# Column-group reads, four more heads made in the recurrence, and a longer head pipeline in a two-layer kernel

## The chip, the cores and the metric

One Trainium2 chip, all 8 NeuronCores, each with the same program on its own two of 16 sequences; the cores exchange nothing. The time is that of the slowest core on the device, in microseconds.

## The reference

The first layer is a recurrent block with 32 heads of 16 channels, in fp32; the second is cross attention, twice, with 16 heads of 128, and an MLP:

```
xa = ln(x); sx = previous token of xa - xa
mixes  = xa + sx * (stack + tanh((xa + sx*maa_x) @ W1) @ W2)        # five of them
w = exp(-exp(decay + tanh(xw @ td1) @ td2));  r, k, v = projections;  g = silu(xg @ Wg.T)
scan over 128 tokens, per head:  a = k v^T;  out = r . (u*a + s);  s = a + w*s
x1 = x + (groupnorm(out) * g) @ Wo.T;   x2 = x1 + sigmoid(..@Wfr.T) * (relu(..@Wfk.T)^2 @ Wfv.T)
for i in 1, 2:                                   # keys and values come from ctx alone
    q = ln(x) @ wq + bq;  keys = ctx @ wk + bk;  values = ctx @ wv + bv   (one bias key and value more)
    x = x + softmax(q . keys / sqrt(128)) @ values @ wo + bo
x = x + gelu(ln(x) @ w_fc1 + b_fc1) @ w_fc2 + b_fc2
```

The 32 cross-attention heads are numbered 0 to 31 through both layers. Their keys and values depend on ctx alone, so they can be made at any time before their head.

## The kernel before

Activations lie with 512 channels as four slices of 128 partitions, and 256 tokens (two sequences of 128) as columns. Every engine runs one list of instructions, written out by hand and tied by semaphores; nothing is reordered.

**Precision.** Early work multiplies whole fp32 operands, which the trace shows as two passes of TensorE per product. From the attention on, weights and activations are split into a high and a low fp32r part; a product is three one-pass matmuls. ScalarE makes the high part (L301, `split_high`), VectorE the low (L306, `split_low`), one unit of 128 x 1024 weights at a time, at the steps that `split_steps` plans.

**Weights.** All weights stream in units of 512 KB from the SP queue. The first 32 (`EARLY`) land in the `whole` and `raw` buffers and are used as they are; the 64 after (`UNITS`) go to one of ten `raw` homes by their number modulo 10, each as soon as the last user of the unit ten before is done (`wait_user`). 22 early loads stand ahead of the recurrence; `LOAD_BESIDE` places one after each of the pairs 5 to 14, `UNIT_BESIDE` two units beside pairs 20 and 26.

**Recurrence.** The state has 16 slots j per head. Work goes by 32 pairs of slots (`NP`; 8 per slice of 128 channels). For a pair, the SP queue reads the values of its two slots back from DRAM (`v_home`), repeated over 16 partitions (L574, a ring of four). VectorE then multiplies keys by them (`inflow_pair`, L746), scans two slots over tokens (`scan_pair`, L756) and weighs with r (`weigh_pair`, L764); its loop issues the multiplication of pair p, the scans of p-1 and the weighing of p-2. A scan waits until TensorE has read the pair four before. TensorE sums over slots by multiplying with selections of 0 and 1 (`sel_r`, L1052), two full products per pair, and puts between them the gate's products and the keys and values of heads 3 to 11 (`early_key` L405, `early_value` L421, bias pass L420), spread evenly by `RECUR_PRODUCTS`. ScalarE evicts keys and values, and sets the first column of each inflow (`set_first`, L619) after waiting for earlier scans. VectorE adds the own term (`own_term`, L771) and subtracts the mean of a head's 16 channels (`gn_center`, L775), which TensorE forms (L938); TensorE sums squares over heads (L942, 128 rows x 32 columns). Heads 0 to 2 are made before the recurrence, 12 to 15 behind it between the group norm's and the second norm's steps, so NE = 16 are made in whole fp32.

**Attention.** TensorE's list for head g is: query of g (L1343), transposes of the probabilities of g-1 (L1369), output product of g-2 (L1397), scores of g (L1360), context of g-1 (L1379), then the halves of keys or values (`make_halves`, L374 and L390) that `spread_halves` gives to that head. ScalarE evicts the query, evicts the transposed probabilities of g-1, takes the exponents of g (L1169, L1171), makes the high part of the context of g-1 (L1183) and splits a unit. VectorE splits the low part of a unit, takes the maximum of g (L1247, L1251), normalises (L1257 to L1262), and makes the low part of the context of g-1 (L310). Between the layers stands a turn: the last outputs, the addition to x, mean (L1436), variance (L1443), square root (L1204), reciprocal and the new h. Heads 16 and 17 are made in turn 0, 18 to 22 in layer 1, 23 to 25 in turn 1, 26 to 31 in layer 2. Turn 2 has no halves; `keep_clock` issues products of zeros there (L1414). The MLP has 16 steps with a Gelu (L1236).

Of the kernel before, what the change touches and what calls it, by code (L numbers as in the profile page):

```python
# [17 lines left out]
P = 128  # L18
# [18 lines left out]
JQ = 4  # L37
NJ = RS // JQ
# [23 lines left out]
NE = 16  # L62
PRE_SLOTS = 12
RECUR_HEADS = range(3, 12)
MADE_IN = (range(18, 23), range(26, HEADS))
# [6 lines left out]
def in_turn(heads, *counts):  # L72

    halves, at = whole(heads), 0
    for n in counts:
# [5 lines left out]
           (((16, 17), (0, 0, 0, 0, 2, 6)), ((23, 24, 25), (1, 1, 2, 1, 2, 5)), ((), (0,) * 6))]  # L81
# [16 lines left out]
EARLY = ([(("k", 0), 3, 0), (("v", 0), 3, 1), (("k", 1), 9, 0)] + [(("r", W_V, half), 6, half) for half in range(2)]  # L98
         + [(("v", 1), 9, 1)] + [(("r", n, half), slot, half) for n, slot in ((W_K, 5), (W_R, 7), (W_G, 8)) for half in range(2)]
         + [((kind, pair), pair - 2, half) for pair in range(2, 5) for half, kind in enumerate("kv")]  # L100
         + [(("r", W_O, half), 4, half) for half in range(2)]
         + [(("k", 5), 3, 0), (("v", 5), 3, 1)]
         + [(("r", n, half), slot, half) for n, slot in ((W_FR, 6), (W_FK, 5), (W_FV, 7)) for half in range(2)]
         + [(("k", 6), 8, 0), (("v", 6), 8, 1), (("k", 7), 9, 0), (("v", 7), 9, 1)])
# [22 lines left out]
def weight_units():  # L127

    first, last = {}, {}
    for n, ((kind, number), halves) in enumerate(STEPS):  # L130
# [6 lines left out]
        for unit in used:  # L137
            first.setdefault(unit, n)
            last[unit] = n
            if kind == "head" and unit[0] == "qo":  # L140
                last[unit] = min(n + 2, STEP_AT[("turn", number // H + 1)])
            elif kind == "mlp":
                last[unit] = n + 1
# [4 lines left out]
UNIT_AT = {unit: n for n, unit in enumerate(UNITS)}  # L148


def split_steps():
# [4 lines left out]
    for n, unit in enumerate(UNITS):  # L156
# [6 lines left out]
        if n >= RING:  # L163
            free = LAST_STEP[UNITS[n - RING]] + 1
# [20 lines left out]
def weights_and_keys(nc, sb, sem, psum, w_in):  # L185
# [21 lines left out]
    k_bias = sb("k_bias", [P, HEADS])  # L207
    v_bias = sb("v_bias", [P, 2 * K], F32R)
# [30 lines left out]
    col_ready, sel_ready, k_bias_set = sem("col_ready"), sem("pair_sel_ready"), sem("k_bias_set")  # L239
    w_hi = sem("w_hi")  # L240
# [38 lines left out]

    def load_early(sp, n):  # L280
# [5 lines left out]
    def wait_raw(eng, n):  # L286

        eng.wait_ge(raw_loaded[n % RING], 16 * (n // RING + 1 + SLOT_LOADS[n % RING]))

    def load_unit(sp, n):  # L290
        if n >= RING:
            wait_user(sp, UNITS[n - RING])
        else:
            for unit in [u for u, slot, _ in EARLY if slot == n][-2:]:
                wait_user(sp, unit)
        sp.dma_start(raw[n % RING][:, :], w_in[len(EARLY) + n]).then_inc(raw_loaded[n % RING], 16)

    def split_high(act, kind, number):
        for n in HIGH_AT.get((kind, number), ()):
            wait_raw(act, n)  # L300
            nc.scalar.activation(w_high[n % RING][:, :], raw[n % RING][:, :], ACT.Copy).then_inc(w_hi, 1)  # L301

    def split_low(dve, kind, number):
        for n in LOW_AT.get((kind, number), ()):
            dve.wait_ge(w_hi, n + 1)
            nc.vector.tensor_tensor(w_low[n % RING][:, :], raw[n % RING][:, :], w_high[n % RING][:, :].bitcast(F32),  # L306
# [53 lines left out]
    def parts(unit):  # L360
        return w[UNIT_AT[unit] % RING]
# [64 lines left out]
    def wait_banks(pe, heads):  # L426
# [10 lines left out]
                  o_mm=o_mm, og=og, parts=parts, place_keys=place_keys, prepare_biases=prepare_biases, proj_mm=proj_mm,  # L437
# [6 lines left out]
def recurrent_programs(nc, s, psum, sb, early_sb, sem, ins, v_home):  # L444
# [4 lines left out]
    ones_e, ones_head, mean_head = const[:, 0, :], const[:, 1, :], const[:, 2, :]  # L449

    vec = sb("vec", [P, NVEC, C])
    heads = sb("heads", [P, C * RH + E])
# [13 lines left out]
    mix1 = early_sb("mix1", [P, C, 5 * DM])  # L466
    mix2 = early_sb("mix2", [P, E])
    mix2g = early_sb("mix2g", [DM, E])
    td1 = early_sb("td1", [P, C, DD])
    td2 = early_sb("td2", [DD, E])  # L470
    sel_r = early_sb("sel_r", [P, RS, P])
    v_rep = [early_sb(f"v_rep{i}", [P, 2, N]) for i in range(REP_RING)]
# [24 lines left out]
    og_sq, og_std = k_t, r_t[0:RH, 0, :]  # L497
# [1133 lines left out]
```

## Time and profile before

| | |
|---|---|
| median of 3 runs (lowest, highest) | 484.01 us (483.69, 486.53) |
| profiled execution | 482.48 us |
| its span on the slowest core (core 4); fastest core | 480.6 us; 471.9 us |
| TensorE matmul, weight load | 446.1 us (93%), 395.2 us (82%) |
| VectorE, ScalarE, GpSimd | 295.9 us, 211.8 us, 0.3 us |
| granted TensorE clock of the cores | 0.977 to 0.989 |
| DMA | 64.11 MB, 133 GB/s |

The page divides the span of the slowest core by engine. The stages can be told from the lines: the first norm and mixes to 79.5 us, the recurrence to 161.5, group norm and feed-forward to 211, turn 0 to 225, the first attention layer to 313, turn 1 to 326, the second to 412, turn 2 to 431, then the MLP. A wait is idle time of an engine with the releaser that ended it. "Granted clock" is the share of TensorE's full clock in a stretch; 1.00 is 2.4 GHz, and a window that lies partly at the lower level, 1.2 GHz, shows a value between. Matmuls are pipelined, so the time from one start to the next, not a matmul's own duration, is what it costs.

### The profile page before, as it was taken

Reading aid. Unit: us, or ns where it says so; the run is one execution under the profiler, and the core shown is the slowest. Engines: PE = TensorE matmul, PEld = TensorE weight load, DVE = VectorE, ACT = ScalarE, POOL = GpSimd, SP = SyncE. Lnnn points to the kernel's source line nnn. Section 1 sums busy time; section 2 is a strip of 40 time slices with the busy share of each in tenths; the row PEclk is TensorE's granted clock in tenths of the full one; section 3 lists DMA queues with packets and bytes.
Section 4 is the critical chain, followed back from the end, with each engine's and each line's share of the span. In section 5 each row is a group of like instructions: output and inputs, shape, how many; then the busy total and the mean of one; then the engine's idle time right before and its main releaser. Section 6 shows DMA issues by size and latency. Waiting matters only on the chain.

```text
span 480.6 us, 7419 instructions; the slowest of 8 cores (471.9 to 480.6 us)
## 1 busy us (share of the span) xinstructions
PE 446.1 (93%) x2802; PEld 395.2 (82%) x2802; DVE 295.9 (62%) x575; ACT 211.8 (44%) x517; POOL 0.3 (0%) x5
## 2 busy tenths in 40 slices
PE   6999999759988999999999999898999998889996
PEld 4867888547766688888999999886999998879996
DVE  3642288569999448445666666585576764366553
ACT  1523213001112236516566567656576655266661
POOL 0000000000000000000000000000000000000000
PEclk8898999889999999999999999999999999899999
DMA  7999656874543000152135163160363426204301
GB/s 196 321 322 326 197 135 147 217 200 160 153 152 117 1 12 34 44 176 87 45 124 185 45 221 131 64 213 30 89 217 90 165 100 213 94 2 136 129 0 45
DMA packets 20962, 64.11 MB, mean 133 GB/s; under 512 B 2368, under 2 KB 3264, under 8 KB 20800
## 3 DMA queue, kind: packets, MB, share of 16 engines
q1 hardware_dynamic: 20928, 63.65, 42.0%
q8 instruction: 23, 0.38, 0.3%
q14 instruction: 11, 0.09, 0.1%
HBM read 62.59 MB, written 1.05 MB: 132 GB/s over the span
## 4 chain that ended last, share of the span: by engine, by line
PE 71%; DVE 13%; DMA 7%; ACT 4%; issue 3%; SPq 0%; DVEq 0%; ACTq 0%
PE psum L1397 15%; PE psum L1343 12%; PE psum L909 10%; DMA r_v_rep<-v_home 6%; PE psum L390 4%; PE psum L374 3%; PE psum L1360 3%; PE psum L405 3%; PE psum L421 3%; PE psum L1379 3%; DVE r_sx L756 2%; PE psum L1369 2%; PE psum L918 2%; DVE r_m L756 2%; PE psum L927 2%
## 5 line engine op out<-in xcount | busy, mean ns | idle before, releaser
L306 DVE TENSOR_TENSOR w_lo<-raw,w_hi 128x1024 fp32r<-128x1024 f32 x64 | 77.0, 1218 | 6.2 <-ACT w_hi L301 5.2
L301 ACT ACTIVATE w_hi<-raw 128x1024 fp32r<-128x1024 f32 x64 | 66.0, 1058 | 3.5 <-DMA raw<-in_weights 3.5
L1397 PE MATMUL psum<-a_c_hi,w_hi 128*128 128x256 f32 x192 | 56.5, 294 | 6.5 <-DVE a_c_lo L310 4.6
L1343 PE MATMUL psum<-a_h_hi,w_hi 128*128 128x256 f32 x192 | 55.1, 287 | 1.9 <-DVE a_h_lo L310 1.5
L1397 PE MATMUL psum<-a_c_hi,w_lo 128*128 128x256 f32 x192 | 54.1, 282 | 0.0
L1397 PE MATMUL psum<-a_c_lo,w_hi 128*128 128x256 f32 x192 | 54.0, 281 | 0.0
L1343 PE MATMUL psum<-a_h_hi,w_lo 128*128 128x256 f32 x192 | 53.8, 280 | 0.0
L1343 PE MATMUL psum<-a_h_lo,w_hi 128*128 128x256 f32 x192 | 53.8, 280 | 0.0
L1169 ACT ACTIVATE a_prob<-psum,a_neg_max 128x128 f32<-128x128 f32 x64 | 22.9, 363 | 54.1 <-DVE a_neg_max L1251 54.1
L1397 PEld LDWEIGHTS psum<-a_c_hi,w_hi 128*128 128x128 f32 x192 | 36.3, 189 | 10.1 <-issue 10.1
L1343 PEld LDWEIGHTS psum<-a_h_hi,w_hi 128*128 128x128 f32 x192 | 36.2, 189 | 4.2 <-DVE a_h_lo L310 2.5
L405 PE MATMUL psum<-r_ctx,whole 128*128 128x256 f32 x128 | 34.1, 395 | 2.9 <-ACT k L347 2.7
L1397 PEld LDWEIGHTS psum<-a_c_lo,w_hi 128*128 128x128 f32 x192 | 36.2, 189 | 0.0
L1343 PEld LDWEIGHTS psum<-a_h_lo,w_hi 128*128 128x128 f32 x192 | 36.2, 189 | 0.0
L1343 PEld LDWEIGHTS psum<-a_h_hi,w_lo 128*128 128x128 f32 x192 | 36.2, 188 | 0.0
L1397 PEld LDWEIGHTS psum<-a_c_hi,w_lo 128*128 128x128 f32 x192 | 36.2, 188 | 0.0
L421 PE MATMUL psum<-raw,r_ctx 128*128 128x256 f32 x128 | 33.0, 388 | 0.0
L405 PEld LDWEIGHTS psum<-r_ctx,whole 128*128 128x128 f32 x128 | 24.4, 195 | 8.7 <-issue 5.5
L746 DVE TENSOR_TENSOR r_inflow<-r_k_t,r_v_rep 128x508 f32<-128x508 f32 x32 | 21.5, 678 | 11.0 <-DMA r_v_rep<-v_home 10.9
L1247 DVE TENSOR_REDUCE a_row_max<-psum 128x2 f32<-128x256 f32 x32 | 13.5, 422 | 22.8 <-PE psum L1360 22.7
L421 PEld LDWEIGHTS psum<-raw,r_ctx 128*128 128x128 f32 x128 | 23.5, 194 | 3.5 <-issue 0.8
L619 ACT ACTIVATE r_inflow<-r_small 128x8 f32<-128x8 f32 x16 | 3.3, 213 | 51.8 <-DVE r_m L756 31.5
(177 smaller groups left out, 934.4 us busy)
## 6 DMA issues: line engine op xcount, KB each, us to landing
raw<-in_weights SPq DMA_DIRECT2D x80, 512.0 KB, 4.4
whole<-in_weights SPq DMA_DIRECT2D x16, 512.0 KB, 16.2
r_v_rep<-v_home SPq DMA_DIRECT2D x32, 256.0 KB
r_sel_r<-in_sel_r SPq DMA_DIRECT2D x1, 1024.0 KB, 19.9
x<-in_x SPq DMA_DIRECT2D x1, 512.0 KB, 6.3
r_ctx<-in_ctx SPq DMA_DIRECT2D x1, 512.0 KB, 6.9
out<-x SPq DMA_DIRECT2D x2, 256.0 KB, 2.1
v_home<-r_gate SPq DMA_DIRECT2D x1, 384.0 KB, 4.8
```

What stands on the lines that cost most here:

```text
L301: nc.scalar.activation(w_high[n % RING][:, :], raw[n % RING][:, :], ACT.Copy).then_inc(w_hi, 1)
L306: nc.vector.tensor_tensor(w_low[n % RING][:, :], raw[n % RING][:, :], w_high[n % RING][:, :].bitcast(F32), ALU.subtract).then_inc(w_lo, 1)
L374: mm = nc.tensor.matmul(K_B, wp[a][:, off + c * P:off + c * P + P], kv[b][:, c, :], start=c == 0 and i == 0, stop=c == C - 1 and i == len( ...
L390: mm = nc.tensor.matmul(V_B, kv[b][:, c, s * L:s * L + L], wp[a][:, c * 2 * K:c * 2 * K + 2 * K], start=False, stop=c == C - 1 and i == le ...
L405: mm = nc.tensor.matmul(K_B, early(unit)[:, off:off + P], ctx[:, c, :], start=c == 0, stop=c == C - 1)
L421: mm = nc.tensor.matmul(V_B, ctx[:, c, s * L:s * L + L], early(unit)[:, c * 2 * K:c * 2 * K + 2 * K], start=False, stop=c == C - 1)
L746: nc.vector.tensor_tensor(pair_of(inflow, p)[:, :, :, 1:L], seqs(k_t, c)[:, :, 0:L - 1].unsqueeze(1).broadcast_to([P, 2, GB, L - 1]), v_re ...
L756: scan = nc.vector.tensor_tensor_scan(pair_of(states, p)[:, j, :], decay[:, p // PC, :, :].rearrange("p b t -> p (b t)"), pair_of(inflow, ...
L909: mm = nc.tensor.matmul(banks[c], s.early(unit)[:, off:off + P], inputs[n][:, kc, :], start=kc == 0, stop=kc == C - 1)
L1169: nc.scalar.activation(prob[b2][:, b, :], S_B[:, b * L:b * L + L], ACT.Exp, scale=SCALE, bias=neg_max[b2][:, b:b + 1], accum_out=row_sum[b ...
L1343: mm = nc.tensor.matmul(dst, wp[a][:, off + c * P:off + c * P + P], src[b][:, c, :], start=c == 0 and i == 0, stop=c == C - 1 and i == len ...
L1397: mm = nc.tensor.matmul(out_bank(c), wp[a][:, PIECE + c * P:PIECE + c * P + P], src[b][:, :], start=False, stop=last and c % 2 == 1 and i ...
```

## The change

- **Reads.** A head's channels are stored in another order within each slice (`order`: slot modulo 4 first), by permuting the columns of Wv and Wg, the rows of Wo and the group norm's vectors on the host. The four slots of a quad then sum into four quarters of 32 output partitions. The reads of two pairs are four products of 128 rows x 32 columns with the same `sel_r` slice, issued together at every second step; `sel_r` shrinks from 1 MB to 64 KB. Values are stored to `v_home` in four transfers instead of two, through a rearranged view.
- **Heads.** `RECUR_HEADS` goes from 3..11 to 3..15; 16 to 19 are made behind the recurrence; 20 and 21 in turn 0, 22 to 25 in layer 1, 26 to 28 in turn 1, 29 to 31 in layer 2. So 36 early loads and 60 units. The recurrence's products are spread from step 2 on to step 34.
- **Own term and mean.** The own term is added by an identity product into the read bank, and a centring matrix (identity minus same/16) gives the centred values at once; ScalarE copies both out and squares. `own_term` and `gn_center` leave VectorE. The sum of squares goes to a quarter of partitions per slice, and the spreading product reads 32 rows from there.
- **First columns** are set by GpSimd instead of ScalarE.
- **Loads** beside the recurrence: one per second pair, pairs 3 to 25.
- **Tables.** `prepare_table` runs a function on one element, so that the table load stands earlier in ScalarE's list.
- **Attention order.** The context comes one head later (g-2, behind the scores), the output one behind that (g-3), the halves move from the end of the head to just behind the query. ScalarE makes the high part of the context ahead of the exponents, VectorE the low part between maximum and normalising. The turns take three outputs and two contexts.
- **Homes.** A unit goes to the home that comes free first, instead of by its number modulo 10.

```diff
-NE = 16
-PRE_SLOTS = 12
-RECUR_HEADS = range(3, 12)
-MADE_IN = (range(18, 23), range(26, HEADS))
+NE = 20
+PRE_SLOTS = 18
+RECUR_HEADS = range(3, 16)
+MADE_IN = (range(22, 26), range(29, HEADS))
-LOAD_BESIDE = {5 + i: PACED + i for i in range(len(EARLY) - PACED)}
-UNIT_BESIDE = {20: 0, 26: 1}
+LOAD_BESIDE = {3 + 2 * i: PACED + i for i in range(12)}
+UNIT_BESIDE = {27: 0, 29: 1}
...
+def homes():
+    home, tenant = [], {}
+    for n, unit in enumerate(UNITS):
+        slot = n if n < RING else min(tenant, key=lambda i: (LAST_STEP[UNITS[tenant[i]]], tenant[i]))
+        home.append((slot, tenant.get(slot), 1 + sum(at == slot for at, *_ in home)))
+        tenant[slot] = n
+    return home
...
+    def prepare_table(act, function):
+        act.wait_ge(words_cleared, 1)
+        nc.scalar.activation(idle_words[:, 1:2], idle_words[:, 0:1], function)
...
-    RECUR_PRODUCTS = [C * (3 + 2 * len(RECUR_HEADS)) * p // NP for p in range(NP + 1)]
+    PRODUCTS = C * (3 + 2 * len(RECUR_HEADS))
+    RECUR_PRODUCTS = [min(PRODUCTS, PRODUCTS * max(p - AHEAD, 0) // NP) for p in range(NP + READ_LAG + 1)]
...
+        pool.wait_ge(small_loaded, 16)
+        pool.wait_ge(td_mm, 1)
+        for u in range(NU):
+            c, q = divmod(u, NJ)
+            if u >= 2:
+                pool.wait_ge(scanned, (u - 1) * 2)
+            nc.gpsimd.tensor_copy(inflow[u % 2][:, :, :, 0], state0[:, c, q * JQ:q * JQ + JQ, :]).then_inc(first_set, 1)
...
-                for j in range(2):
-                    mm = nc.tensor.matmul(READ_B[c % 2], sel_r[:, 2 * q + j, :], pair_of(states, p - READ_LAG)[:, j, :],
-                                          start=q == 0 and j == 0, stop=q == PC - 1 and j == 1)
-                mm.then_inc(read_mm, 1)
+                if q == 1:
+                    pe.wait_ge(diag_ready, c + 1)
+                    nc.tensor.matmul(READ_B[c % 2], s.ident, og[:, c, :], start=False, stop=False)
+                for b in range(JQ):
+                    mm = nc.tensor.matmul(READ_B[c % 2][b * QUAD:b * QUAD + QUAD, :], sel_r[:, q, :],
+                                          pair_of(states, p - READ_LAG - 1 + b // 2)[:, b % 2, :],
+                                          start=q == 0, stop=q == NJ - 1)
+                mm.then_inc(read_mm, 2)
...
         def head(g):                      # TensorE
             query(g)
+            make_halves(halves_made(g))
+            if g % H == 0:
+                open_sums(g // H)
+            if g % H >= 3:
+                output(g - 3)
             if g % H:
                 turn_probs(g - 1)
-            else:
-                open_sums(g // H)
-            if g % H >= 2:
-                output(g - 2)
             score(g)
-            if g % H:
-                context(g - 1)
-            make_halves(halves_made(g))
+            if g % H >= 2:
+                context(g - 2)
```

## Rows read from the trace of the kernel before

**Rows 1.** Busy time by stage: us, then each engine, granted clock, DMA share, GB/s
```profile
79.50:161.50 82.00, 68.37 (x286) 53.05 (x285) 68.10 (x117) 11.25 (x35) 0.00 (x0) 0.96 0.56 160
161.50:211.00 49.50, 49.50 (x230) 42.48 (x229) 27.20 (x52) 20.41 (x38) 0.00 (x0) 1.00 0.11 34
```

**Rows 2.** Waits of 79.5 to 161.5 us: engine and line, releaser, us, times, longest
```profile
DVE r_inflow L746 <- DMA r_v_rep<-v_home: 10.9, 8, 2.5
PE psum L420 <- ACT v L355: 4.6, 3, 2.3
```

**Rows 3.** Busy time in windows of 5 us, same columns
```profile
80.00:85.00 5.00, 5.00 (x25) 4.43 (x24) 2.93 (x5) 0.95 (x3) 0.00 (x0) 1.00 0.99 258
95.00:100.00 5.00, 2.70 (x9) 1.47 (x7) 3.47 (x7) 0.14 (x2) 0.00 (x0) 0.82 0.86 192
```

**Rows 4.** Timeline of the recurrence: start, us, engine, line, operation
```profile
71.83 1.03 PE L976 MATMUL psum<-r_m,whole 128*128 128x256 f32 x4
72.70 1.27 DVE L746 TENSOR_TENSOR r_inflow<-r_k_t,r_v_rep 128x508 f32<-128x508 f32 x2
116.55 0.68 DVE L746 TENSOR_TENSOR r_inflow<-r_k_t,r_v_rep 128x508 f32<-128x508 f32 x1
118.92 0.68 DVE L746 TENSOR_TENSOR r_inflow<-r_k_t,r_v_rep 128x508 f32<-128x508 f32 x1
119.70 1.03 PE L1052 MATMUL psum<-r_m,r_sel_r 128*128 128x256 f32 x4
120.65 0.62 PE L942 MATMUL psum<-r_k_t,r_heads 128*32 128x256 f32 x2
121.20 1.56 PE L421 MATMUL psum<-raw,r_ctx 128*128 128x256 f32 x6
153.34 0.67 DVE L746 TENSOR_TENSOR r_inflow<-r_k_t,r_v_rep 128x508 f32<-128x508 f32 x1
156.89 1.26 DVE L764 TENSOR_TENSOR r_m<-r_m,r_r_t 128x512 f32<-128x512 f32 x2
159.21 1.13 PE L1052 MATMUL psum<-r_m,r_sel_r 128*128 128x256 f32 x4
```

**Rows 5.** The chain that ended last: start, us, what
```profile
161.55 1.73 PE psum L405 x8
418.34 1.99 PE psum L1436 x8
```

**Rows 6.** Timeline of TensorE in heads 3 and 4 of the first layer
```profile
236.12 0.28 PE L1343 MATMUL psum<-a_h_hi,w_hi 128*128 128x256 f32 x1
237.53 0.38 PE L1369 MATMUL psum<-const,a_prob 128*128 128x128 f32 x2
239.99 0.36 PE L374 MATMUL psum<-kv_hi,w_hi 128*128 128x256 f32 x1
240.78 0.28 PE L1343 MATMUL psum<-a_h_hi,w_hi 128*128 128x256 f32 x1
242.29 0.44 PE L1369 MATMUL psum<-const,a_prob 128*128 128x128 f32 x2
245.09 0.36 PE L374 MATMUL psum<-kv_hi,w_hi 128*128 128x256 f32 x1
```

**Rows 7.** Scoring matmuls of either layer: ns min/median/max, first and last start
```profile
L1360 PE MATMUL psum<-k,a_q x64: 272/275/377, 224.8 to 303.0; 128*128 128x128 f32 x64
L1360 PE MATMUL psum<-k,a_q x64: 272/275/377, 325.8 to 406.1; 128*128 128x128 f32 x64
```

**Rows 8.** Split group of the page; timelines at 400 and 430 us
```profile
L306 DVE TENSOR_TENSOR w_lo<-raw,w_hi 128x1024 fp32r<-128x1024 f32 x64 | 77.0, 1218 | 6.2 <-ACT w_hi L301 5.2
400.95 0.42 DVE L1247 TENSOR_REDUCE a_row_max<-psum 128x2 f32<-128x256 f32 x1 [0.82 <-PE psum L1360]
402.94 0.42 DVE L1262 TENSOR_TENSOR a_prob<-a_prob,a_inv 128x256 f32<-128x256 f32 x1
430.26 1.28 ACT L1236 ACT_TABLE_LOAD   x1
```

More of the change, by code:

```diff
@@ L140, in weight_units @@
             if kind == "head" and unit[0] == "qo":
-                last[unit] = min(n + 2, STEP_AT[("turn", number // H + 1)])
+                last[unit] = min(n + 3, STEP_AT[("turn", number // H + 1)])
             elif kind == "mlp":
@@ L464, in recurrent_programs @@
     og = s.og
-    mix1 = early_sb("mix1", [P, C, 5 * DM])
+    with ExitStack() as stack:
+        mix1, td1, td2 = [stack.enter_context(nc.sbuf_tensor(name, shape, F32)) for name, shape in
+                          (("r_mix1", [P, C, 5 * DM]), ("r_td1", [P, C, DD]), ("r_td2", [DD, E]))]
+    v_rep = [early_sb(f"v_rep{i}", [P, 2, N]) for i in range(REP_RING)]
     mix2 = early_sb("mix2", [P, E])
     mix2g = early_sb("mix2g", [DM, E])
[L469 to L472, printed above, removed]
+    sel_r = early_sb("sel_r", [P, NJ, QUAD])
     xa = early_sb("xa", [P, C, GB, L + 1])
@@ L515, in recurrent_programs @@
     mix_const_loaded, sel_loaded = sem("mix_const_loaded"), sem("sel_loaded")
-    v_stored = [sem(f"v_stored{i}") for i in range(2)]
+    v_stored = [sem(f"v_stored{i}") for i in range(C)]
     v_repeated = [sem(f"v_repeated{i}") for i in range(REP_RING)]
@@ L599, in sync @@
             s.load_early(sp, n)
-        for part, (first, last) in enumerate(((0, 1), (1, C))):
-            sp.wait_ge(proj_out, C + last)
-            sp.dma_start(v_home[first:last, :, :].rearrange("c p t -> p c t"), v_t[:, first:last, :]
-                         ).then_inc(v_stored[part], 16)
+        for c in range(C):
+            sp.wait_ge(proj_out, C + c + 1)
+            sp.dma_start(v_home[c, :, :].rearrange("(n b) t -> b n t", b=JQ), v_t[:, c, :]).then_inc(v_stored[c], 16)
         for p in range(NP):
@@ L1040, in tensor @@
         for p in range(NP + READ_LAG):
-            if p < NP:
-                for n in range(RECUR_PRODUCTS[p], RECUR_PRODUCTS[p + 1]):
-                    early_product(n)
-            if p >= READ_LAG:
-                c, q = divmod(p - READ_LAG, PC)
-                if p == READ_LAG:
+            for n in range(RECUR_PRODUCTS[p], RECUR_PRODUCTS[p + 1]):
+                early_product(n)
+            if p >= READ_LAG and (p - READ_LAG) % 2:
+                c, q = divmod((p - READ_LAG) // 2, NJ)
+                if p == READ_LAG + 1:
                     pe.wait_ge(proj_out, 4 * C)
@@ L1072, in tensor @@
         for c in range(C):
-            nc.tensor.matmul(BB[c], heads[0:RH, C * RH + c * P:C * RH + c * P + P], og_std, start=True, stop=True
+            rows = slice(c * RH, c * RH + RH)
+            nc.tensor.matmul(BB[c], heads[rows, RH:RH + P], og_std[rows, :], start=True, stop=True
                              ).then_inc(gn_spread, 1)
         for c in range(C):
-            s.early_value(pe, 13, ctx, c)
+            s.early_value(pe, 17, ctx, c)
         pe.wait_ge(gn_normed, C)
@@ L1198, in turn @@
                 keys_out(behind_output)
+            s.prepare_table(act, ACT.Sqrt)
+            s.split_high(act, "turn", n)
             for c in range(0, C, 2):
@@ L1213, in turn @@
                 nc.scalar.activation(h[0][:, c, :], cen[:, c, :], ACT.Identity, bias=vec[:, n, 1, c:c + 1]).then_inc(h_hi, 1)
+            s.prepare_table(act, ACT.Exp if n < ATT else ACT.Gelu)
         def head(g):
@@ L1418, in turn @@
             make_halves(ahead)
+            if n == ATT:
+                keep_clock(6)
             if n:
-                output(n * H - 2)
-                if n == ATT:
-                    keep_clock(6)
+                output(n * H - 3)
+                context(n * H - 2)
                 turn_probs(n * H - 1)
@@ L1425, in turn @@
                 if n == ATT:
[L1426 removed]
+                    keep_clock(6)
+                output(n * H - 2)
                 context(n * H - 1)
```

191 lines of the change are left out of this document (98 added, 93 removed).

## The prediction

> **What bounds the kernel now.** I read the busy times by stage first. From 161.5 to 211 us TensorE is busy for the whole stretch; from 79.5 to 161.5 us, the recurrence, it is busy 68.4 of 82.0 us and VectorE 68.1 [rows 1]. So the recurrence has something else on its path. The waits of that stretch name it: VectorE waits 10.9 us for the repeated values, and TensorE 4.6 us for ScalarE's evictions of values [rows 2]. In five-microsecond windows the DMA engines are 0.99 busy at 80 us; at 95 us they move 192 GB/s at 0.86 and TensorE's granted clock is 0.82, part of that window at the lower level because TensorE had waited [rows 3]. The timeline then gives prices: free of DMA waits, VectorE's turn for one pair of slots takes 2.37 us (116.55 to 118.92) [rows 4].
>
> In the attention layers the timeline shows two kinds of head. Head 3, behind two halves of a head's values, goes from query to query in 4.66 us (236.12 to 240.78), of which the last 0.79 is the half of a key behind it; so a head alone is 3.87. Head 4 with the same work takes 5.10: 0.10 late at its transposes and 0.34 more before its last product (242.29 to 245.09, against 237.53 to 239.99) [rows 6]. A loop from scores through maximum, exponent, probabilities and the low half of the context back to TensorE thus asks about 5.1 us per head: a head with fewer halves would be no shorter today. Scoring runs from 224.8 to 303.0 and from 325.8 to 406.1 us: 78.2 and 80.3 us for 15 steps each [rows 7].
>
> **The reads (recurrence).** Today 64 reads of 128 columns, two per pair of slots. One fp32 product is two passes, and four products take 1.73 us, 0.433 each [rows 5]; 64 are 27.7 us. After, there are also 64, in 16 groups of four, each 32 columns wide into its own quarter of the output partitions. Nothing in this trace runs two such products at once. Bounds: no overlap, 1.73 us a group; full overlap, 0.43. A narrow product exists (the variance, 128x32): it takes 0.55 us to the next product, where a wide one takes 0.43, and the product ahead of it loses about 0.08 [rows 4]; so each group pays 0.2 for changing the shape, both ways. I take the middle. Matmuls start in program order, and the two passes of a product use the same quarter: only the second pass of one can run beside the first of the next. That makes five pass times of 0.216 instead of eight, 1.08, plus 0.2.
>
> The Trainium skill, "TensorEngine Tiling (Array Packing)", Theoretical Speedup, gives up to four times for 32 columns; by it a group is 0.43 plus 0.2, the first bound. The Trainium skill's "TensorE: Matmul & The Clock Gate", Part 3, says against this change that a weight load runs beside a matmul only where their row groups differ, and all four reads use all rows.
>
> **The heads moved.** Four more heads' keys and values are made in the recurrence, in whole fp32: eight products and a bias pass each, 3.7 us (8 x 0.433 plus about 0.25). They leave the layers, where each is four halves of 0.79.
> TensorE in the recurrence after: gates 12 x 0.433 = 5.2; 13 heads x 3.7 = 48.1; four identity products that add the own term, 1.7; means and variances 3; reads 16 x 1.28 = 20.5: 78.5 us. It begins at 71.8 [rows 4], so it is through at 150.3. VectorE needs for 30 pairs from 72.7 on 29 x 2.37 + 4.8 (the time from the last start of line 746, 153.3, to the last weighing, 158.15) = 73.5: 146.2 [rows 4]. The eight additions and subtractions of the own term and the mean leave it (each reads one bank, 0.42 us in [rows 8]); they are not in the 2.37. TensorE is now the later one, by four microseconds; with 1.5 us for waits between the two the reads end at 152. Today they end at 160.1 (159.21 plus four passes) [rows 4]. **Gain 8 us.**
>
> DMA: one weight load of 512 KB per two pairs instead of per pair, so 1.05 MB per two pairs. At 258 GB/s that is 4.1 us, under VectorE's 4.74; at the 192 GB/s of the worst stretch 5.5, 0.35 us per pair over 24 pairs, 8 us late on VectorE's 146, so 154 [rows 3]. I take no delay beyond TensorE's, since the ring is four pairs deep and the backlog of 80 us comes from loads with every pair. Four stores of the values, 128 KB each, stand on the SP queue where two stood, one issue more each and less data ahead of them, as sel_r shrinks from 1 MB to 64 KB: nothing. First columns are set by GpSimd, which waits for a scan finished more than a pair's weighing (0.66 us) ahead of use: hidden, and worth less than 1 us if it is slow. ScalarE then no longer sits in that wait, which removes TensorE's 4.6 us [rows 2]; they are inside the sum.
>
> **Norm and feed-forward.** TensorE is dense, so the square-root table fetched ahead and the shorter wait give nothing; the four spreading products on 32 rows each may overlap, 8 passes to 5: **0.6**.
>
> **Attention, layer 1.** Work between first and last scoring, today: 15 x 3.87, less the output that head 1 lacks (1.5) = 56.5, plus 20 halves, 16.2 (values are 0.82): 72.7 of 78.2 [rows 7], 5.5 of stalls. After: outputs and contexts come one head later, so another 1.9 moves into the turn; 16 halves, 13.0: 67.6. The loop now has output, halves and query between scoring and transposes, 3.3 us or more, against 2.6 to 3.0 us for maximum, exponent, probabilities [rows 8]. VectorE's round with one weight split (1.22) behind them is about 4.2, below 4.66 [rows 8]. Stalls 2.5, mostly in the first two heads and where two units are split in one head. 70.1. The turn, 22.8 us from 303.0 to 325.8 now, gets the 1.9 and loses a wait for the low context, but the split of weights stands ahead of that context on VectorE: between +1.9 and -0.1, I take 0.8. **Gain 7.3.**
> **Layer 2.** Today 56.5 + 24 halves (19.4) = 75.9 of 80.3. After 54.6 + 12 halves (9.7) + 4 of stalls, as three heads have no half: 68.3. **Gain 12.0.**
> **Turns.** From the last scoring, 406.1, to the mean, 418.3 [rows 5, 7], 12.2 us go. After: three outputs 4.5, three contexts 1.1, transposes 0.1, 20 fillers of 0.12, two waits for the low context and one for the sums added, 0.75 each: 10.4, so **1.8**. The square-root table of turns 0 and 1 lies beside the variance's products for most of its 1.28 us [rows 8]: between nothing and 1.28 each, I take 0.35, **0.7**. All tables ahead of that lie under a dense TensorE. The Gelu table, 1.28 us, stands before the first Gelu while TensorE waits [rows 8]: **1.2**. The free homes for weights only keep loads two heads ahead of their splits; nothing waits for such loads today, and nothing after.
>
> Sum: 8 + 0.6 + 7.3 + 12.0 + 1.8 + 0.7 + 1.2 = 31.6. The profiled execution took 482.5 us (span 480.6 and 1.9 around): 450.9. The median is 1.5 above it: **452 us.**
>
> **Rivals.**
> *Reads one after another.* TensorE's recurrence is 78.5 + 16 x 0.65 = 89, ending at 161 to 163: no gain there, none in the spreading: 452 + 10.5, **463**. For it: no overlap in the trace. Chance 0.18.
> *Weight loads exposed.* If the 0.12 us that a narrow product takes over a wide one is its weight load left bare, and is paid by each of 64, that is 7.7 us more than the serial case: **471**. Against it: it is the only narrow product there, so its two changes of shape explain it as well. Chance 0.03. The Trainium skill's "TensorE: Matmul & The Clock Gate", Part 3, would make it so.
> *All four at once.* Groups of 0.63: TensorE needs 68 us, VectorE sets the end at 147 to 148.5: 4 earlier: **448**. The Trainium skill's "TensorEngine Tiling (Array Packing)" would make it so. Chance 0.17.
> *The loop stays the floor.* If heads still take 5.1 us, the layers take 76.5 each: gains of 1.7 and 3.8 less the turn's 0.8, in place of 19.3: **466**. For it: VectorE now does the low context ahead of the probabilities. Chance 0.15.
> *DMA sets the recurrence*, 155 with its tail: **455**. Chance 0.05.
> *Slower.* On ScalarE the context of head g-2 now stands ahead of the exponent of head g, and it comes behind the scores on TensorE. If a head's small work falls in series, it is 2.6 us from scores to probabilities (400.95 to 403.36 and 0.2 before it), two splits of weights at 1.22 and two readings of the context at 0.42: 5.9 us [rows 8], against 5.28 now (158.5 us for 30 steps [rows 7]). That is 30 x 0.6 = 18 lost, where the rest gains 12: **490**. It decides from 5.7 us per head. Against it: the two engines run beside each other now, in heads of 4.66 us [rows 6]. Chance 0.03.
> *It does nothing*: the heads moved are hidden nowhere and the loops hold; within 1%. Chance 0.03.
> The forecast itself keeps 0.36.
>
> **Numbers.** 452. The range takes in the quick end (448 less 4 for layers without stalls) and the loop's 466: 443 to 467, leaving out less than 2 in 10. A measurement of this kernel tells about 1% from no change. Faster by over 1%: all but the last two, 0.94; same 0.03; slower 0.03.
>
> **What would show it.** The last read at about 152 us, with TensorE busy nearly all of the recurrence and VectorE waiting for reads. The starts within a group of four reads: 0.22 us apart by pairs for the forecast, 0.43 serial, near 0 for the rival. The wait for repeated values under 3 us. Scoring to scoring 4.7 us per head, 70 and 68 us per layer, no wait for the low context in a layer. If the heads stay at 5.1 us, the step on the loop is wrong; if the reads end at 160, that on overlap.

## The result: 457.0 us, 5.7% less

The changed kernel takes 456.99 us (456.24 to 458.97) against 484.51 us; the ratio is 0.943 (95% interval 0.939 to 0.948). The forecast was 452 us, range 443 to 467. The profiled execution took 457.63 us; its slowest core is again core 4, with a span of 455.8 us, 24.8 less than before.

The next table cuts core 4's span at the same places in both profiles, by the first or last start of a line, with the median of the eight cores behind it. The last column is what the prediction's sum said, the 0.7 us for the square-root tables divided between the turns and the 0.8 us of the turn taken out of layer 1.

| stage | before, core 4 (median) | after, core 4 (median) | change, core 4 | forecast |
|---|---|---|---|---|
| to VectorE's first multiplication (`inflow_pair`) | 63.5 (61.4) | 66.5 (65.3) | +3.0 | 0 |
| from there to the last read | 96.5 (92.8) | 84.1 (83.9) | -12.4 | -8 |
| to Wo's first product | 11.4 (11.4) | 12.2 (12.5) | +0.8 | -0.6 |
| feed-forward, turn 0, to the first scoring | 53.4 (53.4) | 56.5 (55.9) | +3.1 | -0.35 |
| layer 1, first to last scoring | 78.2 (78.2) | 70.0 (70.0) | -8.2 | -8.1 |
| turn 1 | 22.8 (22.8) | 24.6 (24.6) | +1.8 | +0.45 |
| layer 2 | 80.3 (80.4) | 68.5 (68.6) | -11.8 | -12.0 |
| last scoring to the mean of turn 2 | 12.2 (11.5) | 10.7 (10.7) | -1.5 | -1.8 |
| from there to the end | 62.3 (62.3) | 62.7 (62.8) | +0.4 | -1.2 |

In eight of the twelve profiles taken for the experiments one half of the chip, cores 0 to 3 or 4 to 7, had a lower granted clock than the other; there the stages are read from the four cores of the other half, which are named.

### The profile page after: what moved, and what is told of

It reads as the page before. It is cut to its first block, busy times and chain, and to the rows that moved or that the text cites. A ratio compares the mean times of both kernels' runs of the same rounds, so it can differ in the third digit from the quotient of the medians.

```text
span 455.8 us, 7374 instructions; the slowest of 8 cores (446.3 to 455.8 us)
## 1 busy us (share of the span) xinstructions
PE 429.6 (94%) x2776; PEld 374.7 (82%) x2776; DVE 290.1 (64%) x559; ACT 213.3 (47%) x518; POOL 19.2 (4%) x22
## 4 chain that ended last, share of the span: by engine, by line
PE 70%; DVE 14%; DMA 8%; ACT 5%; issue 2%; SPq 0%; DVEq 0%; ACTq 0%
PE psum L1428 14%; PE psum L1374 12%; PE psum L933 11%; DMA r_v_rep<-v_home 6%; PE psum L434 3%; PE psum L1391 3%; PE psum L1410 3%; PE psum L403 3%; PE psum L450 3%; PE psum L419 3%; PE psum L942 2%; PE psum L951 2%; DVE r_inflow L788 2%; DVE r_m L798 2%; DVE r_sx L798 2%
## 5 line engine op out<-in xcount | busy, mean ns | idle before, releaser
L335 DVE TENSOR_TENSOR w_lo<-raw,w_hi 128x1024 fp32r<-128x1024 f32 x60 | 72.6, 1220 | 5.7 <-ACT w_hi L329 3.4
L329 ACT ACTIVATE w_hi<-raw 128x1024 fp32r<-128x1024 f32 x60 | 62.3, 1054 | 0.0
L1374 PE MATMUL psum<-a_h_hi,w_hi 128*128 128x256 f32 x192 | 57.5, 299 | 1.9 <-DVE a_h_lo L339 1.3
L434 PE MATMUL psum<-r_ctx,whole 128*128 128x256 f32 x160 | 41.9, 396 | 0.0
L450 PE MATMUL psum<-raw,r_ctx 128*128 128x256 f32 x160 | 40.8, 392 | 0.0
L434 PEld LDWEIGHTS psum<-r_ctx,whole 128*128 128x128 f32 x160 | 30.4, 196 | 9.0 <-issue 5.0
L450 PEld LDWEIGHTS psum<-raw,r_ctx 128*128 128x128 f32 x160 | 29.2, 195 | 6.2 <-issue 2.8
L376 ACT ACTIVATE k<-psum,k_bias 128x256 f32<-128x256 f32 x32 | 15.1, 470 | 34.2 <-PE psum L434 32.9
L842 DVE SCALAR_TENSOR_TENSOR r_m<-psum,r_vec,r_sx 128x256 f32<-128x256 f32 x20 | 8.5, 480 | 28.8 <-PE psum L951 22.7
L1210 ACT ACTIVATE a_c_hi<-psum,cols 128x256 fp32r<-128x256 f32 x32 | 15.2, 474 | 22.7 <-PE psum L1410 22.7
## 6 DMA issues: line engine op xcount, KB each, us to landing
whole<-in_weights SPq DMA_DIRECT2D x18, 512.0 KB, 11.4
```

The lines of the kernel that those rows point to most:

```text
L329: nc.scalar.activation(w_high[slot][:, :], raw[slot][:, :], ACT.Copy).then_inc(w_hi, 1)
L335: nc.vector.tensor_tensor(w_low[slot][:, :], raw[slot][:, :], w_high[slot][:, :].bitcast(F32), ALU.subtract).then_inc(w_lo, 1)
L376: nc.scalar.activation(k_s[u][:, :], K_B, ACT.Identity, bias=k_bias[:, u:u + 1]).then_inc(k_out, 1)
L434: mm = nc.tensor.matmul(K_B, early(unit)[:, off:off + P], ctx[:, c, :], start=c == 0, stop=c == C - 1)
L450: mm = nc.tensor.matmul(V_B, ctx[:, c, s * L:s * L + L], early(unit)[:, c * 2 * K:c * 2 * K + 2 * K], start=False, stop=c == C - 1)
L1210: nc.scalar.activation(c_s[g % 2][0][:, :], CTX_B, ACT.Identity, bias=v_gone[:, g:g + 1]).then_inc(c_hi, 1)
```

## The profile after

Busy time of the recurrence (us, then PE, PEld, DVE, ACT, POOL, granted clock, DMA share, GB/s):

```profile
81.00:151.50 70.50, 63.65 (x366) 44.41 (x365) 66.26 (x112) 15.90 (x38) 17.31 (x13) 1.00 0.74 211
```

VectorE is busy 66.26 of 70.5 us, TensorE 63.65. Before, both were at 68 of 82 us [rows 1]. VectorE is now nearly full and TensorE has some room, where the forecast had it the other way round. The waits say the same, here of 79.5 to 160 us:

```profile
PE psum L1077 <- DVE r_sx L806: 4.2, 4, 1.9
DVE r_inflow L788 <- DMA r_v_rep<-v_home: 2.2, 3, 1.3
PE psum L1077 <- DVE r_m L806: 1.3, 1, 1.3
```

VectorE's wait for repeated values fell from 10.9 us [rows 2] to 2.2, TensorE's for ScalarE's values is gone, and TensorE's reads now wait 5.5 us for the weighing. The timeline of TensorE shows groups of four reads (L1077), eight passes each:

```profile
89.13 0.59 PE L434 MATMUL psum<-r_ctx,whole 128*128 128x256 f32 x2
89.66 0.64 PE L1077 MATMUL psum<-r_sx,r_sel_r 128*32 128x256 f32 x8
90.22 1.56 PE L434 MATMUL psum<-r_ctx,whole 128*128 128x256 f32 x6
...
148.00 0.64 PE L1077 MATMUL psum<-r_sx,r_sel_r 128*32 128x256 f32 x8 [1.90 <-DVE r_sx L806]
148.47 0.59 PE L966 MATMUL psum<-r_k_t,r_heads 128*32 128x256 f32 x2
150.37 0.71 PE L1077 MATMUL psum<-r_m,r_sel_r 128*32 128x256 f32 x8 [1.30 <-DVE r_m L806]
151.56 1.22 PE L962 MATMUL psum<-r_og,const 128*128 128x256 f32 x2 [0.48 <-ACT r_og L658]
```

From a group's start to the next product are 0.57 us (89.66 to 90.22); four full products took 1.73 [rows 5]. Within the group of 89.66 the trace has the starts of four passes within 0.02 us and those of the other four from 0.24 to 0.26 us behind the first: the four products run beside each other. In the last rows TensorE waits 1.90 and 1.30 us for the last weighings. The granted clock of 150 to 155 us is 0.66, partly at the lower level, behind these waits; core 6 with almost the same waits (1.43 and 1.30 us) kept 1.00. The last group ends at 151.1 us, and 0.48 us more go for a copy by ScalarE.

The layers, by the scoring matmuls' first and last start:

```profile
L1391 PE MATMUL psum<-k,a_q x64: 272/275/377, 219.3 to 289.3; 128*128 128x128 f32 x64
L1391 PE MATMUL psum<-k,a_q x64: 275/275/377, 313.9 to 382.4; 128*128 128x128 f32 x64
```

78.2 and 80.3 us [rows 7] have become 70.0 and 68.5. A head with one half now mostly goes from scoring to scoring in 4.65 to 4.77 us (255.20 to 259.87, L1391), with TensorE's products without a gap:

```profile
254.98 0.38 PE L1400 MATMUL psum<-const,a_prob 128*128 128x128 f32 x2
255.20 0.61 PE L1391 MATMUL psum<-k,a_q 128*128 128x128 f32 x4
255.64 0.61 PE L1410 MATMUL psum<-a_p,v 128*128 128x128 f32 x4
256.01 0.36 PE L1374 MATMUL psum<-a_h_hi,w_hi 128*128 128x256 f32 x1
...
259.65 0.38 PE L1400 MATMUL psum<-const,a_prob 128*128 128x128 f32 x2
259.87 0.71 PE L1391 MATMUL psum<-k,a_q 128*128 128x128 f32 x4
```

The extra 3 us of the first stage and of the feed-forward go with the clock. These are windows of the kernel before, then of the changed one, same columns as above:

```profile
20.00:40.00 20.00, 20.00 (x86) 13.79 (x85) 9.60 (x20) 7.63 (x18) 0.00 (x0) 1.00 1.01 329
185.00:190.00 5.00, 5.00 (x26) 4.41 (x25) 4.53 (x11) 2.95 (x7) 0.00 (x0) 1.00 0.01 2
```

```profile
20.00:40.00 20.00, 20.00 (x67) 12.90 (x66) 8.95 (x18) 3.37 (x9) 0.00 (x0) 0.75 1.00 329
185.00:190.00 5.00, 5.00 (x21) 4.24 (x20) 3.02 (x6) 2.86 (x6) 0.00 (x0) 0.81 0.12 28
194.00:199.00 5.00, 5.00 (x21) 4.24 (x20) 0.00 (x0) 3.02 (x6) 0.00 (x0) 0.81 0.24 76
```

TensorE is busy the whole of each window, but 86 matmuls became 67, and 26 became 21, at a granted clock of 0.75 and 0.81 instead of 1.00. From 184 to 199 us the clock is 0.81 in every window, even in windows of 1 us. So this value is no mixture of full clock and the lower level within a window, as the note on the clock ahead of the prediction would have it.

## The experiments

"Recurrence" is VectorE's first multiplication to the last read, as in the table. Where a span is given, compare it with 444.2 to 448.8 us, the changed kernel's on cores 4 to 7 of its second profile. In the edits "..." stands for lines or words left out.

**All reads into one quarter.**

```
-... READ_B[c % 2][b * QUAD:b * QUAD + QUAD, :], ... start=q == 0, stop=q == NJ - 1)
+... READ_B[c % 2][0:QUAD, :], ... start=q == 0 and b == 0, stop=q == NJ - 1 and b == JQ - 1)
```

> All 64 narrow reads go into the first 32 output partitions (the own term too), so that the four of a group cannot lie in four quarters; the sums of the other quarters are left out. Everything else is the changed kernel. Theory (four reads in four quarters run at once, a group of four costs 0.57 us as in the trace of the changed kernel): one behind the other a group costs 1.7 to 1.9 us, 16 groups 18 to 21 us more on TensorE; about 6 us of that falls into TensorE's waits for VectorE in the recurrence, so first to last read 69.4 grows to 81 to 85 us and the kernel is at 469 to 473 us. Rival (a narrow read is cheap by its size, the quarters do nothing): group 0.6 us, time 457 us.

Measured on cores 0 to 3: recurrence 96.4 us, first to last read 81.9, spans 457.6 to 460.6. Core 1's timeline:

```profile
90.00 1.91 PE L1077 MATMUL psum<-r_m,r_sel_r 128*32 128x256 f32 x8
91.85 1.99 PE L434 MATMUL psum<-r_ctx,whole 128*128 128x256 f32 x8
```

and its busy time from first to last read:

```profile
73.60:155.50 81.90, 81.90 (x365) 54.12 (x365) 67.00 (x112) 15.61 (x37) 14.31 (x13) 1.00 0.59 181
```

The same products take 1.85 us a group, eight passes of 0.217 and 0.11 for the shape. In four quarters they take 0.57: the four run at once, and with thirteen heads' products beside them that is worth 12.5 us of recurrence. TensorE is busy all of 81.9 us, as the prediction's serial rival had it. The Trainium skill, "TensorEngine Tiling (Array Packing)", Theoretical Speedup, says up to four times where the small dimension is 32 or less. The trace agrees: 1.85 to 0.57 us is 3.2 times.

**The order of the attention of before**, in the changed kernel: `context(g - 1)`, `output(g - 2)`, `make_halves` at the end of `head`, and the same on ScalarE and VectorE.

> The changed kernel with the order of the attention of before in all three lists (context one head behind, output two, halves at the end of the head), and its turns. Theory (the loop of the old order asks about 5.1 us of a head whatever its halves): layers of 76.5 us each instead of 70.0 and 68.6, turn 1 1.8 us shorter: time 457 + 6.5 + 7.9 - 1.8 = 469.6. Rival (the layers shrank because they have fewer halves): layers at 71 and 69 us, time 456.

Measured on cores 0 to 3: 76.5 to 76.6 us for layer 1 and 76.0 to 76.1 for layer 2, spans 459.1 to 466.3. The first theory's 76.5 holds: with the old order the four and twelve halves taken away give 1.7 and 4.3 us, with the new one 8.2 and 11.8. (Turn 1 was 23.3 to 24.8, not 1.8 shorter on all cores.)

**The old distribution of heads**, in the changed kernel. First with the loads' places kept:

```
-NE = 20
+NE = 16
...
-RECUR_HEADS = range(3, 16)
-MADE_IN = (range(22, 26), range(29, HEADS))
+RECUR_HEADS = range(3, 12)
+MADE_IN = (range(18, 23), range(26, HEADS))
...
-LOAD_BESIDE = {3 + 2 * i: PACED + i for i in range(12)}
+LOAD_BESIDE = {3 + 2 * i: PACED + i for i in range(10)}
```

> The changed kernel, but only heads 0 to 11 before the end of the recurrence, 12 to 15 behind it, 16 to 31 from halves at the places of the kernel before (20 halves in layer 1, 24 in layer 2). Theory (VectorE sets the recurrence, so the four heads' 14.8 us of TensorE ride there for nothing, and in the layers a half costs its own 0.79 us): first to last read stays at 68 to 69.5 us; layer 1 70.0 + 4 x 0.79 = 73.2, layer 2 68.5 + 12 x 0.79 = 78; time 457 + 12.5 = 469.5. Rival (TensorE sets the recurrence): reads 60 us or less and the time only 1 to 4 us over the changed kernel.

Measured on cores 0 to 3, at a mean granted clock of 0.95 to 0.96: first to last read 85.7 to 89.8 us, where both theories had less. The spans of these cores, 479.3 to 486.1 us, are no shorter than those of the kernel before beside it on the same four cores (472.5 to 480.6), and the median of six executions is 502.4 us against its 493.3: with this edit nothing is left of the gain. On core 1, from first to last read, VectorE waits for repeated values four times, up to 13.6 us, and the SP queue itself waits for products of TensorE that free a weight's home:

```profile
DVE r_inflow L788 <- DMA r_v_rep<-v_home: 21.3, 4, 13.6
SPq L292 <- PE psum L450: 23.5, 2, 17.7
```

So a load whose home is still in use stands on the queue, and the repeated values stand behind it. By the lists, fewer products beside the pairs make those that free the homes later. With the loads put later:

```
-LOAD_BESIDE = {3 + 2 * i: PACED + i for i in range(12)}
-UNIT_BESIDE = {27: 0, 29: 1}
+LOAD_BESIDE = {p: PACED + i for i, p in enumerate((3, 5, 7, 9, 11, 13, 21, 23, 28, 30))}
+UNIT_BESIDE = {}
```

> Head distribution of the kernel before in the changed kernel again, now with the loads beside the recurrence placed later (pairs 3 to 13 for the first six, then 21, 23, 28, 30; no unit beside it), so that the SP queue never stands in front of a home still in use. Theory (VectorE sets the recurrence, the four moved heads lay in TensorE's idle time; the first try lost 19 us in the reads because the SP queue waited for a home and the repeated values behind it came late): first to last read 68 to 70 us. Rival (fewer products beside it make the recurrence longer or shorter by themselves): over 74 or under 66 us. Layer 2 as in the first try, 84 us, of which about 5.5 are waits for the low part of weights.

Measured on all cores: 471.0 us (two executions); first to last read 67.8 to 69.7 us, recurrence 80.8 (median) against 83.9; 72.2 us for layer 1, 84.3 for layer 2. The first theory holds nearly: the four heads, 14.8 us of TensorE, cost 3 us there at most (the loads' places differ too). This is core 0 from first to last read, VectorE busy 67.46 of 67.8 us and TensorE 52.79, so that VectorE's own work is what sets the recurrence here:

```profile
76.70:144.50 67.80, 52.79 (x306) 34.52 (x305) 67.46 (x115) 12.40 (x30) 21.16 (x13) 0.97 0.60 176
```

Layer 2 lost 15.7 us, 9.5 of them the twelve halves, 5 the wait of a value's first product for the low part of its weights, the rest not divided:

```profile
PE psum L416 <- DVE w_lo L335: 5.0, 2, 2.5
```

Beside the run with the old order this shows that order and heads have to change together. With the old heads the new order brings layer 1 from 78.2 to 72.2 us, but makes layer 2 longer, 84.3 for 80.4; with the old order the new heads bring 1.7 and 4.3 us; together they bring 8.2 and 11.8.

**The own term on VectorE**: `own_term` and a copy of the centred values put back into its loop, no identity product.

> The changed kernel with the own term added by VectorE, and the centred values copied out by VectorE, as eight operations of 0.42 us in its loop; no identity product. Theory (VectorE sets the recurrence): first to last read longer by 6 to 8 x 0.42 = 2.5 to 3.4 us, time 460. Rival (TensorE or the transfers set it): under 1 us, time 457.

Measured on cores 0 to 3: recurrence 83.2 to 84.9 us, as without, spans 445.5 to 449.6. The rival's number held, and the theory's 2.5 to 3.4 us did not come. Both rows are core 1, first to last read, the undo first, then the changed kernel:

```profile
72.80:141.50 68.70, 61.53 (x354) 42.99 (x357) 67.80 (x118) 13.49 (x31) 18.45 (x13) 1.00 0.74 215
```

```profile
75.50:144.10 68.60, 63.48 (x366) 44.36 (x365) 66.39 (x112) 15.56 (x37) 11.70 (x13) 1.00 0.73 213
```

VectorE is 1.4 us busier and its waits are 1.0 us shorter (0.6 against 1.6). So the transfers keep almost the same pace as VectorE, and what is taken from VectorE turns mostly into a wait for repeated values. Neither alone is the bound of the changed kernel's recurrence.

**The loads' old pace**, in the changed kernel:

```
-LOAD_BESIDE = {3 + 2 * i: PACED + i for i in range(12)}
-UNIT_BESIDE = {27: 0, 29: 1}
+LOAD_BESIDE = {5 + i: PACED + i for i in range(12)}
+UNIT_BESIDE = {20: 0, 26: 1}
```

> The changed kernel with the loads of weights as before: one beside every pair from 5 on, units beside 20 and 26. Theory (the transfers' pace, not the reads, gave most of the shorter recurrence): VectorE waits 5 to 8 us for the repeated values as in the kernel before instead of 1 to 2.3, first to last read 73 to 76 us, time 461 to 463. Rival (the waits went because the channels' order or the four stores changed): 69 us, 457.

Measured on all cores: recurrence 93.5 us (median; 89.8 to 96.8), the kernel before has 92.8; 464.2 us, ratio to the kernel before 0.961 (0.956 to 0.967). The first theory's mechanism holds and its sizes were too small: VectorE waits 7.3 to 14.4 us for repeated values on the eight cores, where 5 to 8 were expected. Core 1 has the most:

```profile
DVE r_inflow L788 <- DMA r_v_rep<-v_home: 14.4, 13, 2.4
DVE r_sx L798 <- PE psum L1077: 0.6, 1, 0.6
```

**The loads' new pace alone**, in the kernel before, beside that kernel run again on the same chip:

```
-LOAD_BESIDE = {5 + i: PACED + i for i in range(len(EARLY) - PACED)}
-UNIT_BESIDE = {20: 0, 26: 1}
+LOAD_BESIDE = {5 + 2 * i: PACED + i for i in range(len(EARLY) - PACED)}
+UNIT_BESIDE = {27: 0, 29: 1}
```

> The kernel before with one edit: its ten loads of weights beside the recurrence stand beside every second pair (5 to 23), the two units beside 27 and 29. Reads, heads and lists as before. Theory (the pace of the loads is the largest part of the recurrence's gain, and TensorE, 68.5 us busy, has room): VectorE's wait for repeated values falls from 7 to under 3 us, first to last read from 78.9 to 72 to 74.5 us, time 5 to 6 us below the kernel before. Rival (with full reads TensorE and ScalarE's order hold the recurrence as well): 77 us or more, under 2 us.

> The kernel before once more, for a second profile of its eight cores. Theory (the lower granted clock of the first 80 us and of the feed-forward in the profile of the changed kernel belongs to the execution, not to the change): the first read starts anywhere from 72 to 82 us on the eight cores and the stretch from Wo's first product to the first scoring lies at 53.4 to 56.5 us on one half of the chip or both. Rival (the change brings the lower clock with it): the first read at 74 to 78 us and 53.4 us on all eight, as in the first profile.

Measured on cores 4 to 7: recurrence 85.1 to 86.9 us, against 92.4 to 95.8 of the kernel before. VectorE's longest waits on core 6, before and then paced, where it waits for no repeated values at all and the longest wait is for the last reads:

```profile
DVE r_inflow L746 <- DMA r_v_rep<-v_home: 10.1, 10, 2.6
```

```profile
DVE r_og L771 <- PE psum L1052: 2.9, 1, 2.9
```

By medians the edit gives 9.0 us of the recurrence; the whole change gives 8.9 and carries four more heads. The spans of these cores are 464.7 to 470.4 us against 472.6 to 477.8, by medians 8.5 less, where 5 to 6 were expected. What the second profile of the kernel before says of the clock stands further down.

**No tables fetched ahead**: `prepare_table` does nothing.

> The changed kernel without any table fetched ahead: each function's table stands just before its first use. Theory (one table at most ever had TensorE wait: in the kernel before and after, the Gelu's table and a split of weights stand one behind the other between the last high part of h and the first Gelu): no stage changes by more than 0.6 us, time 457. Rival (the tables fetched ahead gave the 1.2 us and 0.7 us of the sum): 1 to 2 us slower, in turn 1 and in the stretch from the mean of turn 2 to the end.

Measured: 453.6 us, ratio to the kernel before 0.941 (0.933 to 0.949), no slower than the changed kernel's 0.943; turn 1 24.6 us, mean to end 62.3. The first theory holds.

**Three mends**: the table of the exponent or Gelu right behind the turn's square root (`std_ready`) instead of behind the high parts of h; `UNIT_BESIDE = {}`; the recurrence's products spread over `NP + 2` steps instead of `NP`. The edit also moves `gn_out(C - 2)` on ScalarE ahead of the last evictions of the recurrence, a fourth change that the text below does not name.

> The changed kernel with three edits: the table of the exponent and of the Gelu is fetched right behind the square root of the turn, where ScalarE waits 2.3 us for VectorE; no unit is loaded beside the recurrence; the products of the recurrence are spread over two steps more. Theory: the stretch from the mean of turn 2 to the end is 1.2 us shorter (62.7 to 61.5); turn 1 by 0.3; the waits for repeated values at the last pairs go (1 to 2 us) and TensorE has work while it waits for the last weighing, so last read to Wo 1 us shorter: 453 to 454.5 us. Rival (the table is hidden but the first output waits for the split anyway; the later products push the group norm): 457.

> The changed kernel once more, beside the kernel with three mends on one chip. 455 to 458 us; stages as in its first profile: 69 us of reads, layers 70.0 and 68.6, 62.3 to 62.7 from the mean to the end.

> The kernel with three mends beside the changed kernel. Theory: 1.2 us less from the mean to the end, up to 1 us less between last read and Wo, reads the same or 0.7 us longer: 1.5 to 2.5 us below the changed kernel. Rival (the later products take back what the table gives): within 0.5 us of it.

Measured: 453.1 us, ratio to the kernel before 0.938 (0.933 to 0.942). That is no gain over 457.0 us: on the same chip the kernel without fetched tables had 453.6, and beside the changed kernel itself the mended one has 460.2 us to its 460.5, within the rival's 0.5. The changed kernel's second profile has its stages as expected, but not its time (455 to 458). By stages on cores 4 to 7 of these two: mean to end 60.8 to 61.4 us against 62.4 to 62.8, turn 1 24.4 against 24.6, last read to Wo 10.9 against 10.9 to 12.5, but recurrence 83.1 to 85.6 against 81.9 to 83.1. The stretch behind the mean holds none of the other edits, so its 1.5 us are the table's; the recurrence takes them back. Which of the other three edits does that wasn't told apart, and the table alone wasn't run.

ScalarE of the changed kernel, then of the mended one, at the Gelu:

```profile
403.52 0.51 ACT L1242 ACTIVATE a_h_hi<-a_cen,norm_vec 128x256 fp32r<-128x256 f32 x1 [0.28 <-DVE a_cen L1333]
404.04 1.28 ACT L303 ACT_TABLE_LOAD   x1
405.34 0.20 ACT L303 ACTIVATE idle_words<-idle_words 128x1 f32<-128x1 f32 x1
405.45 1.04 ACT L329 ACTIVATE w_hi<-raw 128x1024 fp32r<-128x1024 f32 x1
406.39 0.46 ACT L1266 ACTIVATE a_g<-psum,cols 128x256 f32<-128x256 f32 x1
```

```profile
390.64 1.28 ACT L303 ACT_TABLE_LOAD   x1
...
395.21 0.51 ACT L1243 ACTIVATE a_h_hi<-a_cen,norm_vec 128x256 fp32r<-128x256 f32 x1 [0.28 <-DVE a_cen L1333]
395.63 1.04 ACT L329 ACTIVATE w_hi<-raw 128x1024 fp32r<-128x1024 f32 x1
396.95 0.48 ACT L1266 ACTIVATE a_g<-psum,cols 128x256 f32<-128x256 f32 x1 [0.28 <-PE psum L1374]
```

## Why the prediction held, and where it didn't

**The two attention layers, 20.1 us of the sum: right in mechanism and size.** 70.1 and 68.3 us were forecast, 70.0 and 68.5 measured. The old loop's floor of 5.1 us is shown by the old order, 76.5 and 76.1 us where 76.5 each stood in the rival; that rival fell because the new order takes 4.65 to 4.77 us a head, which is TensorE's own work.

**The reads: wrong in mechanism.** The step took five pass times and 0.2 us, 1.28 us a group, because only the second pass of a product was to run beside the first of the next. It measured 0.57, with four starts within 0.02 us, and the rival "all four at once" had 0.63. (The prediction calls that rival's bound the first of its two; it is the second.) Its consequence came too: TensorE is not the later one, VectorE and the transfers behind it are. The rival's 147 to 148.5 us for the last read are 83.5 to 85 us behind the first multiplication's 63.5 in the profile before; 84.1 was measured. The forecast's 152 was nearly met (the last group ends at 151.1) by luck, by two errors that cancel: TensorE was not late, and the recurrence began 3.0 us later.

**What paid for the recurrence: not what the argument put first.** The sum counted 30 pairs at 2.37 us free of waits for transfers, and a line under "DMA" said why they go: the backlog came from loads with every pair. That line carried the gain: the pace alone gives 9 us in the kernel before, and without it the changed kernel is back at 93.5. The overlapped reads made room for four heads (14.8 us of TensorE) at a cost of 3 us at most, and it is the halves missing in the layers that this buys; one behind the other they would cost 12.5 us. What the reads give with nine heads' products is not told apart: the kernel before at the new pace has 85.8 us (median of eight cores) and the changed one with the old heads 80.8, and these 5 us are the reads', the first columns', the own term's and the later loads' together. The eight operations taken from VectorE are worth nothing here, as the sum assumed.

**From 448 to 457.** With the quick reads the sum would have said 448 us, a span of 445. The measured span is 10.8 more. On core 4 these are 3.0 us before the recurrence and 3.1 + 0.35 in the feed-forward and turn 0, nearly all with the clock; 1.4 between last read and Wo; 1.35 in turn 1; 1.6 behind the mean of turn 2; 0.3 in turn 2 and 0.2 in layer 2: 11.3, less 0.4 in the recurrence and 0.1 in layer 1.

- *Last read to Wo.* Forecast 0.6 us less. On cores 1 and 6, where the clock stays at 1.00, it takes 10.9 us for 11.4, as forecast; on the others the clock is partly at the lower level and it takes 12.2 to 13.6. That the overlapping spreading products are what gives the 0.6 was not shown.
- *Turn 1.* The step chose +0.8 between +1.9 and -0.1; on core 4 the moved output and context came whole. (Three of the eight cores stood at 24.3 us before, so that theirs is 0.3.) TensorE waits 0.47 and 1.13 us for two low contexts where it waited 1.84 for one: the wait was divided, not removed. By the lists this is the split ahead of the context; no run removed it.
- *Gelu table.* Forecast 1.2 us, measured none: 62.3 us with the table ahead or at its first use. The step took "ahead" as hidden. In the rows above the table stands behind the last high part of h, and the split and the Gelu follow without a gap, 2.35 us from there to the Gelu before and after. Behind the square root, where ScalarE idles for VectorE, it is hidden and gives 1.5.
- *Square-root tables.* Forecast 0.7 us; the run without them has the same turn 1 and at clock 1.00 0.2 us more in the feed-forward and turn 0 (54.0 against 53.8).
- *Turn 2.* -1.5 on core 4 for -1.8; four of the eight cores stood at 10.7 us before, so that their gain is nothing.

**The clock.** In the feed-forward of core 4 the granted clock is 0.81 for the 15 us from 184 to 199. An estimate from that: 15 x 0.19 = 2.9 us lost, of the 3.1. The kernel before has such a stretch too. Its first profile has none, and takes 53.4 us on all eight cores; in its second, cores 0 to 3 take 55.6 to 56.1 us and cores 4 to 7 again 53.4. These are core 0 and core 4 of that second profile:

```profile
205.00:210.00 5.00, 5.00 (x21) 4.24 (x20) 0.00 (x0) 0.00 (x0) 0.00 (x0) 0.81 0.32 108
190.00:195.00 5.00, 5.00 (x25) 4.41 (x24) 2.65 (x3) 2.16 (x2) 0.00 (x0) 1.00 0.30 105
```

So such a stretch comes with the execution, and the kernel before has it as well. The change may still make it more frequent: all 16 cores of the higher-clock parts of the kernel before's profiles, paced or not, have 53.4 us, and those of the changed kernel and its variants 53.8 to 55.4. With the clock at 1.00 throughout, the changed kernel takes 53.8 us (all cores of the run with the loads' old pace): 0.4 us come with the change, where 0.35 less was forecast, and no run shows why. The first stage shows no cost of the change either: on cores 4 to 7 of one chip it takes 60.9 to 61.9 us before and 58.4 to 63.7 with it. What brings the 0.81 no run shows.

## What to carry to other kernels

When an engine in a loop waits for a transfer that shares its queue with bulk loads, change the loads' pace first and alone: here two lines gave 9 us that a rewrite of the reads was thought to bring. Narrow products into four quarters of the output partitions give TensorE room, which is worth something once work that is on the path elsewhere is moved into it. A load placed where its buffer is still in use holds up everything behind it on its queue, so that its place has to be found anew when the work beside it changes. A table fetched ahead helps only in a place where its engine idles; ask what stood there before.

## What the runs showed of the hardware

- Four fp32 products of 128 x 32 on 256 columns, each in its own quarter, take 0.57 us, and 1.85 us in one quarter. All eight weight loads (0.106 to 0.109 us each) lay beside matmuls although every product uses all 128 rows. The Trainium skill, "TensorE: Matmul & The Clock Gate", Part 3, lists a weight load as overlapping only where the row group differs, and in its mechanism also names loads into the background weight buffer. The trace does not agree with the first alone: a load left bare for each would make the serial group 2.6 us, and it is 1.85.
- With TensorE busy in the whole window the granted clock still stood at 0.81 for 15 us (184 to 199 us of core 4) in the changed kernel, and in the second profile of the kernel before on four of eight cores. 21 matmuls fit into 5 us there, 25 or 26 at 1.00.
- VectorE and the transfers behind it traded time: 1.4 us more work, 1.0 us less wait, the same end.
- A fetched activation table took 1.28 us, and the next operation on ScalarE started 0.02 us behind it (404.04 to 405.34).
